# Last stage of a four-layer kernel: the last expert's rows in a third plane, and two planes summed while its pairs still run

## The edit

`back1` gets a third plane (4096 more rows, zeroed with the others). What the last expert computes is scattered to that plane: ScalarE adds 8192 to the row number of a first choice and 4096 to that of a second one, whose own number already has 4096 in it. The first two planes are loaded when the scatters of turn 34 have landed, and the third when all have. Planes one and two and the residual are added for batches 0 and 1 on VectorE after turn 37, for batch 2 after turn 38, for 3 to 5 after turn 39, and for 6 and 7 on GpSimd behind its last scatter. The third plane is then added for batch 0 on VectorE and for 1 to 7 on GpSimd. A semaphore increment that nothing waited for (`keep1`) is dropped.

```diff
-        back1 = nc.dram_tensor("back1", (2 * N, D), F32).ap()
+        back1 = nc.dram_tensor("back1", (3 * N, D), F32).ap()
+        to_third = sb("to_third", [P, CT])
-        out_sb = back0_sb
+        third_sb = out_sb = back0_sb
-                         .to_broadcast([P, N // P, 2 * D])).then_inc(s["st_zero"], 16)
+                         .to_broadcast([P, 3 * N // (2 * P), 2 * D])).then_inc(s["st_zero"], 16)
 # SyncE
             for name, before in SCATTERED4:
-                sp.wait_ge(s[name], before + 32 * TURNS4 // RING4)
+                sp.wait_ge(s[name], before + 32 * (TURNS4 - PAIRS) // RING4)
             for name, first, last in LOADS4:
                 for k in range(2):
                     sp.dma_start(back1_sb[:, k, first * TB:last * TB], back1_v[:, k, first * TB:last * TB, :]) \
                         .then_inc(s[name], 16)
+            for name, before in SCATTERED4:
+                sp.wait_ge(s[name], before + 32 * TURNS4 // RING4)
+            for name, first, last in LOADS4:
+                sp.wait_ge(s[name], 32)
+                sp.dma_start(third_sb[:, first * TB:last * TB, :], back1_v[:, 2, first * TB:last * TB, :]) \
+                    .then_inc(s[name], 16)
 # VectorE
+            nc.vector.tensor_scalar(to_third[:], mask4[:, E - 1, :], -float(N), float(2 * N), ALU.mult, ALU.add) \
+                .then_inc(s["first4"], 1)
+            def both4(*batches):
+                for b in batches:
+                    for name, first, _ in LOADS4:
+                        if b == first:
+                            v.wait_ge(s[name], 32)
+                    at = slice(b * TB, (b + 1) * TB)
+                    nc.vector.tensor_tensor(back1_sb[:, 0, at], back1_sb[:, 0, at], back1_sb[:, 1, at], ALU.add) \
+                        .then_inc(s["sum4"], 1)
+                for b in batches:
+                    v.wait_ge(s["sum4"], b + 1)
+                    at = slice(b * TB, (b + 1) * TB)
+                    nc.vector.tensor_tensor(xsum4[:, b], back1_sb[:, 0, at], res[:, at, :], ALU.add) \
+                        .then_inc(s["both4"], 1)
 # VectorE, end of turn4
+                if isinstance(n, int) and n == TURNS4 - 3:
+                    both4(0, 1)
+                if isinstance(n, int) and n == TURNS4 - 2:
+                    both4(2)
 # VectorE, behind the turns
-            add4(0)
+            both4(3, 4, 5)
+            v.wait_ge(s["both4"], 1)
+            v.wait_ge(s[LOADS4[0][0]], 48)
+            nc.vector.tensor_tensor(xsum4[:, 0], xsum4[:, 0], third_sb[:, 0:TB, :], ALU.add).then_inc(s["res4a"], 1)
             for n in range(B):
-                v.wait_ge(s[("res4a", "res4b")[n % 2]], n // 2 + 1)
+                if n == 0:
+                    v.wait_ge(s["res4a"], 1)
+                else:
+                    v.wait_ge(s["res4b"], n)
...
-                add4(n + 1)
 # ScalarE, row numbers of a turn
+                if isinstance(n, int) and n >= TURNS4 - PAIRS:
+                    for u in range(2):
+                        col = (n - TURNS4 + PAIRS) * 2 + u
+                        ins = nc.scalar.activation(back[:, p % RING4, u:u + 1], rows4[:, p % RING4, u, D:D + 1],
+                                                   ACT.Identity, bias=to_third[:, col:col + 1])
+                    ins.then_inc(s["back4"], 1)
 # GpSimd, behind the turns
-            for n in range(B):
+            g.wait_ge(s[LOADS4[-1][0]], 32)
+            for n in range(B - 2, B):
+                at = slice(n * TB, (n + 1) * TB)
+                nc.gpsimd.tensor_tensor(back1_sb[:, 0, at], back1_sb[:, 0, at], back1_sb[:, 1, at], ALU.add) \
+                    .then_inc(s["sum4b"], 1)
+            for n in range(B - 2, B):
+                at = slice(n * TB, (n + 1) * TB)
+                g.wait_ge(s["sum4b"], n - B + 3)
+                nc.gpsimd.tensor_tensor(xsum4[:, n], back1_sb[:, 0, at], res[:, at, :], ALU.add) \
+                    .then_inc(s["both4b"], 1)
+            for n in range(1, B):
                 for name, first, _ in LOADS4:
                     if n == first:
-                        g.wait_ge(s[name], 32)
-                at = slice(n * TB, (n + 1) * TB)
-                nc.gpsimd.tensor_tensor(back1_sb[:, 0, at], back1_sb[:, 0, at], back1_sb[:, 1, at], ALU.add) \
-                    .then_inc(s["sum4"], 1)
-                if n % 2 == 1:
-                    g.wait_ge(s["sum4"], n + 1)
-                    nc.gpsimd.tensor_tensor(xsum4[:, n], back1_sb[:, 0, at], res[:, at, :], ALU.add) \
-                        .then_inc(s["res4b"], 1)
+                        g.wait_ge(s[name], 48)
+                if n < B - 2:
+                    g.wait_ge(s["both4"], n + 1)
+                else:
+                    g.wait_ge(s["both4b"], n - B + 3)
+                nc.gpsimd.tensor_tensor(xsum4[:, n], xsum4[:, n], third_sb[:, n * TB:(n + 1) * TB, :], ALU.add) \
+                    .then_inc(s["res4b"], 1)
```

More of the change, by code:

```diff
@@ L72 @@
 x_proj z_proj tap0 tap_a tap_b conv_done z_silu x_silu fold eo_t eo_out fwd mult y_done inv v_copy comb gate o_proj
-res1 bn1 aggr1 dev1 rstd1 ln1 keep1 xt_t1 xt1 logits1 rt1 onehot1 cum1 rank1 slot1 place1 pos1 tags1 scat1
+res1 bn1 aggr1 dev1 rstd1 ln1 xt_t1 xt1 logits1 rt1 onehot1 cum1 rank1 slot1 place1 pos1 tags1 scat1
 plan2 table2 st_pad back2 row2a row2b row2c row2d rows_t2 x2 w_up2 w_down2 up2 relu2 down2 y2 scat2a scat2b
@@ L78 @@
 total first4 row4a row4b row4c row4d row4e merge4 back4 tanh4 share4 ld_fc_a ld_fc_b rows_t4 x4 up4 gelu4 tile4 down4 y4 scat4a scat4b scat4c
-ld_back1a ld_back1b ld_back1c ld_back1d ld_back1e shift4 passed sum4 res4a res4b ln4 ln4_half
+ld_back1a ld_back1b ld_back1c ld_back1d ld_back1e shift4 passed sum4 both4 sum4b both4b res4a res4b ln4 ln4_half
 """.split()
@@ L436, in _ @@
                     expert_weights((e + 1) % 2, e + 1)
+            back1_v = back1.rearrange("(k t p) d -> p k t d", p=P, k=3)
+            out_v = t["out"].rearrange("(t p) d -> p t d", p=P)
             for name, before in SCATTERED4:
-                sp.wait_ge(s[name], before + 32 * TURNS4 // RING4)
-            back1_v = back1.rearrange("(k t p) d -> p k t d", p=P, k=2)
-            out_v = t["out"].rearrange("(t p) d -> p t d", p=P)
+                sp.wait_ge(s[name], before + 32 * (TURNS4 - PAIRS) // RING4)
             for name, first, last in LOADS4:
@@ L1204, in shift4 @@
                                                op0=ALU.mult, op1=ALU.mult).then_inc(s["shift4"], 1)
-            def add4(n):
-                if n % 2 == 0 and n < B:
-                    v.wait_ge(s["sum4"], n + 1)
-                    at = slice(n * TB, (n + 1) * TB)
-                    nc.vector.tensor_tensor(xsum4[:, n], back1_sb[:, 0, at], res[:, at, :], ALU.add) \
-                        .then_inc(s["res4a"], 1)
-            add4(0)
+            both4(3, 4, 5)
+            v.wait_ge(s["both4"], 1)
+            v.wait_ge(s[LOADS4[0][0]], 48)
+            nc.vector.tensor_tensor(xsum4[:, 0], xsum4[:, 0], third_sb[:, 0:TB, :], ALU.add).then_inc(s["res4a"], 1)
             for n in range(B):
                 b = n % GB
-                v.wait_ge(s[("res4a", "res4b")[n % 2]], n // 2 + 1)
+                if n == 0:
+                    v.wait_ge(s["res4a"], 1)
+                else:
+                    v.wait_ge(s["res4b"], n)
                 for k in range(TB):
@@ L1264, in rows_out @@
                 if not isinstance(i, int) or i < GROUPS - 1:
-                    nc.scalar.copy(res[:, ds(i * GT + b * TB, TB), :], rows[:, b]).then_inc(s["keep1"], 1)
+                    nc.scalar.copy(res[:, ds(i * GT + b * TB, TB), :], rows[:, b])
                 a.wait_ge(s["xt_t1"], n + 1)
@@ L1397, in back4 @@
                 wait(a, s[name], before + k * 32)
-                nc.scalar.copy(back[:, p % RING4, :], rows4[:, p % RING4, :, D:D + 1].rearrange("p u a -> p (u a)")) \
-                    .then_inc(s["back4"], 1)
+                if isinstance(n, int) and n >= TURNS4 - PAIRS:
[5 more added lines that the diff above has]
+                else:
+                    nc.scalar.copy(back[:, p % RING4, :],
+                                   rows4[:, p % RING4, :, D:D + 1].rearrange("p u a -> p (u a)")) \
+                        .then_inc(s["back4"], 1)
                 wait(a, s["y4"], (n - RING4 + 1) * 2)
@@ L1432, in _ @@
             a.preload_act_table(ACT.Gelu)
+            a.wait_ge(s["first4"], 3)
             pair_rows(0, 0)
```

## What the kernel has to compute

```
x = norm(x + long_convolution(x)); x = norm(x + top1_experts(x)); x = norm(x + linear_attention(x))
# last layer
logits = xf @ w_g;  topv, topi = top_k(logits, 2);  probs = softmax over the two
h       = gelu(einsum("ecd,edh->ech", exp_batches, c_fc))
exp_out = einsum("ech,ehd->ecd", h, c_proj)
out     = einsum("nec,ecd->nd", cb, exp_out)
x = layernorm(x + out)
```

## The kernel as it stood

| what | value |
|---|---|
| median of 3 runs | 693.99 us (693.09 to 694.68) |
| profiled execution | 691.93 us, its span 690.1 us |
| mean granted clock of TensorE | 0.875 |
| PE busy | 520.4 us (75%) |
| DVE busy | 342.4 us (50%) |
| POOL busy | 323.4 us (47%) |
| ACT busy | 272.8 us (40%) |
| last scatter issued by POOL | at 657.70 us |
| first load of the planes issued | at 660.04 us |

### One profiled run, no edit

How to read it: one execution, slowest core, us unless ns; L and a number is a source line. 1 busy time by engine, 2 the same in 40 slices (tenths; PEclk the granted TensorE clock), 3 DMA queues, 4 the chain that set the end, 5 groups by cost and what they waited for, 6 DMA issues and landing times.

```text
span 690.1 us, 10622 instructions
## 1 busy us (share of the span) xinstructions
PE 520.4 (75%) x2908; PEld 425.0 (62%) x2908; DVE 342.4 (50%) x1218; ACT 272.8 (40%) x719; POOL 323.4 (47%) x345
## 2 busy tenths in 40 slices
PE   4989998979968429999916967742089999999900
PEld 2735746638548318999914756542079999999900
DVE  2237286596555523444436788662034444443336
ACT  2433244334001104555526567630034544445407
POOL 2227254475553433454520026767615554555555
PEclk9999999999989658999967788965589999999965
DMA  8699900000023141222121001111234444434175
GB/s 313 243 318 342 363 4 1 20 12 30 29 66 128 35 125 43 66 64 59 43 67 56 2 15 49 48 44 55 65 85 144 133 118 142 118 109 134 44 223 154
DMA packets 61324, 70.83 MB, mean 103 GB/s; under 512 B 7458, under 2 KB 54315, under 8 KB 60386
## 3 DMA queue, kind: packets, MB, share of 16 engines
q1 hardware_dynamic: 54146, 57.58, 27.0%
q0 software_dynamic: 7136, 12.75, 5.7%
HBM read 39.25 MB, written 33.07 MB: 105 GB/s over the span
## 4 chain that ended last, share of the span: by engine, by line
PE 58%; DVE 14%; issue 9%; POOL 8%; ACT 6%; DMA 4%; SPq 1%; POOLq 0%; DVEq 0%; ACTq 0%
PE bank L773 10%; PE bank L782 10%; PE bank L644 7%; PE bank L654 6%; PE bank L509 6%; PE bank L490 4%; PE bank L698 2%; PE bank L593 2%; POOL x_slots L1493 2%; ACT eo L1352 2%; DVE acc L817 2%; DVE prod L829 2%; PE bank L462 1%; PE bank L764 1%; DVE prod L1095 1%
## 5 line engine op out<-in xcount | busy, mean ns | idle before, releaser
L1547 POOL DMA_INDIRECT back<-kspec,back x126 | 123.7, 981 | 139.6 <-DVE kspec L1018 48.6
L782 PE MATMUL bank<-spec,folded 128*128 128x128 f32 x640 | 83.9, 275 | 0.0
L782 PEld LDWEIGHTS bank<-spec,folded 128*128 128x128 f32 x640 | 80.6, 192 | 2.0
L773 PE MATMUL bank<-km_b,spec 128*128 128x256 f32 x320 | 78.0, 388 | 1.1 <-ACT km_b L1407 1.1
L1188 DVE TENSOR_SCALAR kspec<-bank,v_sb 128x128 f32<-128x128 f32 x80 | 28.2, 352 | 86.9 <-PE bank L782 86.9
L1413 ACT ACTIVATE folded<-bank 128x512 f32<-128x512 f32 x80 | 47.8, 597 | 58.4 <-PE bank L773 58.4
L509 PE MATMUL bank<-dft,spec 128*128 128x256 f32 x256 | 61.6, 394 | 9.3 <-POOL spec L1464 9.1
L1566 POOL DMA_INDIRECT first<-res_rows,pos x32 | 31.4, 980 | 70.8 <-issue 67.9
L773 PEld LDWEIGHTS bank<-km_b,spec 128*128 128x128 f32 x320 | 58.8, 194 | 8.5 <-issue 0.9
L490 PE MATMUL bank<-eo,dft 128*128 128x512 f32 x128 | 59.3, 608 | 2.8 <-DVE conv L841 2.1
L509 PEld LDWEIGHTS bank<-dft,spec 128*128 128x128 f32 x256 | 49.3, 198 | 19.6 <-POOL spec L1464 10.3
(11 more groups left out here) (188 smaller groups left out, 924.6 us busy)
## 6 DMA issues: line engine op xcount, KB each, us to landing
second<-blank SPq DMA_DIRECT2D x1, 5280.0 KB, 23.5
first<-blank SPq DMA_DIRECT2D x1, 5280.0 KB, 38.7
gated<-first SPq DMA_DIRECT2D x40, 132.0 KB, 2.1
xs<-second SPq DMA_DIRECT2D x40, 132.0 KB, 2.3
back<-blank SPq DMA_DIRECT2D x1, 4096.0 KB, 32.9
zs<-back SPq DMA_DIRECT2D x6, 512.0 KB, 6.3
gated<-x_slots SPq DMA_DIRECT2D x23, 132.0 KB, 2.1
km_b<-in_kernel_dft SPq DMA_DIRECT2D x3, 768.0 KB, 9.7
```

The lines of the kernel that those rows point to most:

```text
L773: ins = nc.tensor.matmul(bank[4 * a + c // 2][:, (c % 2) * 2 * P:(c % 2 + 1) * 2 * P], fc[:, u, c * P:(c + 1) * P], pairT[:, a, :], start= ...
L782: ins = nc.tensor.matmul(bank[2 + k][:, 0:D], hid1[:, a, c, k * P:(k + 1) * P], proj[:, u, c, :], start=(c == 0), stop=(c == HC - 1))
L1547: nc.gpsimd.indirect_dma_start(out=dst, out_offset=bass.IndirectOffsetOnAxis(ap=back[:, q, u:u + 1], axis=0), in_=y[:, buffer, u, :], in_o ...
```

## Timing with the edit

Change in run time: -0.6%.

The changed kernel takes 689.73 us (median of 5 runs, 687.78 to 691.57), the kernel before 694.68 us beside it (median of 5, 693.09 to 694.83). The ratio is 0.994, with a 95% interval from 0.9919 to 0.996: 0.6% faster by the ratio (2.8 to 5.6 us), 4.95 us between the medians. The prediction was 690.3 us with a range from 688.3 to 692.3.

A forecast was written before the change was run, and what follows sets the result against it. The end was taken as bound by a chain behind the last scatter: loads, GpSimd's sums, VectorE's statistics, ScalarE's outputs. 2.8 + 1.7 - 1.0, with 0.55 already in it, or about 3.7 us, gave 690.3 us, range 688.3 to 692.3.

The forecast's parts named there:

- 2.8 + 1.7 - 1.0: Behind the last scatter: batch 1 ready earlier, VectorE's sum gone, less a loss to slow small operations; given as about 3.7 us.
- The first output: ScalarE's first output in the tail was to start 4.5 us earlier, at about 668.3 instead of 672.79.
- Batch 1 was to be ready: In the tail, batch 1 was to be ready at about 665.7 with the delay, against 668.5: 2.8 us.
- VectorE's sum with the residual: Between batches in the tail, VectorE was to lose its residual sum of 1.73 us, counted as 1.7.
- 14.4 us of the kernel before: ScalarE's eight batches of outputs at the end, 14.4 us, read as near what ScalarE alone needs.
- About 1 us was to be lost again: Beside GpSimd's seven adds until about 674.5, VectorE's small operations stay at 1 us instead of 0.16, returning 1 us.
- VectorE's four sums behind turn 37: After turn 37, 4 x 0.65 us against 2.27 idle put turn 38's gated result and all later scatters 0.55 later.
- The sums of batch 2: Behind turn 38, claimed hidden, as the last scatters follow each other at GpSimd's own pace.
- The two planes' loads: Loads from about 642.5 beside compute; a risk if their 4 MB held up the last scatters and VectorE's sums.
- the way to a slower kernel: Early loads hold up scatters and sums, GpSimd enters the tail some 4 us late, time 695.5; chance of slower 0.04.
- The larger zero fill: In an early stretch of the kernel, taken as free.

## Afterwards

### Why the prediction was right

The time, 689.73 us, lay 0.6 us from the 690.3 predicted. The direction, the size and the main mechanism (fewer bytes and fewer sums behind the last scatter) were right; several terms of the sum were off and made up for each other, which is luck. The main cause of the outcome is the last stage. Measured from the start of TensorE's eight 128x256 multiplications in the last turn to the end of ScalarE's last output, it took 37.45 us before and 34.07 us after, 3.38 us less; the forecast was 3.7 (its own terms, 2.8 + 1.7 - 1.0, make 3.5), and the medians differ by 4.95, with an interval of the ratio that allows 2.8 to 5.6. The larger part of the gain in these traces comes from taking the sums of the first two planes and the residual out of what follows the last loads, the rest from loading one plane there instead of two. With the old number of bytes put back and the sums left moved, this stretch took 35.16 us; with the old sums and half the bytes, 35.85 us. So the move of the sums is worth 1.8 to 2.3 us, and the bytes 1.1 to 1.6, together with the number of loads, which falls with them. Each figure is from one execution. The whole times do not separate the two parts: the ratios to the kernel before were 0.9969 and 0.9964.

Point by point:

- The first output was forecast 4.5 us earlier, and it started 4.65 us earlier: at 671.18, or 668.14 when the 3.04 us are taken off by which the whole last turn came later in the profiled execution, against 672.79 before. Of its two terms one was too large and the other too small. Batch 1 was to be ready 2.8 us earlier. It was ready 2.13 us earlier (669.42, or 666.38, against 668.51), because GpSimd's last scatter ended 1.09 us later instead of 0.55, and GpSimd then waited 0.36 us for the load of batch 1, which had no place in the forecast. Taking VectorE's sum with the residual out from between the batches was to give 1.7 us. From the start of batch 1's statistics to the first output it took 1.63 us (669.55 to 671.18) instead of 4.25 (668.54 to 672.79), 2.62 less: besides the sum of 1.73 us, VectorE's operation on 128x4 elements in that place took 0.16 us instead of 0.98.
- The 1.73 us were what the sum took beside a GpSimd addition, not what a VectorE addition in that place must cost. With three of the last additions put back between the batches, each took 0.69 us, as it began just ahead of a GpSimd addition or found GpSimd idle, the first output came only 0.62 us later, and the stretch took 31.75 us instead of 34.07. ScalarE's outputs then followed each other without a pause and took 12.75 us. So the 14.4 us of the kernel before were not near what ScalarE alone needs, as the prediction read them, and the changed kernel, with 15.69, leaves more of it open.
- About 1 us was to be lost again behind the first output, because GpSimd's seven last additions would run without a pause until about 674.5 and hold up VectorE's small operations. Right in size (1.27 us were given back), mostly wrong in cause. VectorE's tiny operation on 128x4 elements did take 1.28 us, twice, beside a GpSimd addition and 0.16 alone, but the kernel before had two of 1.20 as well. 0.87 of the 1.27 us lie between the first output and the second, because GpSimd did not run without a pause: it stood still for 0.36 and 1.95 us, as the load of batches 2 and 3 landed 7.1 us after the first issue. Its additions ended at 678.74, or 675.70. The forecast had counted one addition too many (seven of 1.26 us from 665.7, though the first of them ends there), which hid part of this.
- VectorE's four sums behind turn 37 were to delay the gated result and the scatters by 0.55 us. This term was too small and its mechanism only part of it. The gated result came 0.19 us late. In addition, and unforeseen, the last scatters took 1.24, 0.98, 1.10 and 1.50 us on GpSimd instead of 0.98 each, and the load behind them was issued 1.16 us late. With VectorE's sums left out all four took 0.98 us again, and the stretch took 33.04 us, so the sums beside the scatters cost about 1 us. The sums of batch 2 were called hidden, as the scatters follow each other at GpSimd's own pace. The pauses between the scatters did stay at 0.30 us, but that pace was not fixed: the scatter beside batch 2's sums took 1.24 us.
- The two planes' loads beside the last turns did not hold up the scatters: with these loads in place and no sums on VectorE the scatters took 0.98 us. So the way to a slower kernel that the prediction named did not open.
- Twelve sums on VectorE are cheap only ahead of GpSimd's additions. With those of batches 0 to 2 moved behind the last turn, six sums took 1.5 us each beside GpSimd's, and the stretch took 36.42 us, 2.35 more. That the first batches' sums stand between the last turns is a needed part of the gain.
- The larger zero fill was taken as free. Its store landed 38.4 us after its issue instead of 32.9. No run isolated it. With the larger fill and the same granted clock as before in the early stretches (0.93 from 25 to 50 us, 1.00 from 100 to 150), the kernel without VectorE's early sums began its last turn at 650.36 instead of 649.76, so 0.60 us is what the fill can have cost there. The change of the whole time (4.95 us between the medians) is not smaller than that of the last stage (3.38 us); its interval, from 2.8 us, leaves room for a cost of that size.

The Trainium skill, page "SBUF — State Buffer", section "Who interferes with whom", says that a VectorE instruction with two inputs in SBUF contends with a GpSimd instruction that reads SBUF. The traces agree: two-input additions on VectorE took 0.62 to 0.69 us away from GpSimd's additions or begun just ahead of one, and up to 1.5 to 1.8 us beside them, and the scatters went from 0.98 to as much as 1.50 us.

### What to carry to other kernels

Work that does not depend on the last result can be split off by giving the late results a place of their own; what is then left behind the last landing sets the end, so count there both the bytes and the additions. Put the early sums where both engines that could contend have slack, since two-input additions on VectorE and GpSimd's work lengthen each other, and don't take a duration measured beside a busy neighbour as the price of an operation. Set two traces side by side from a landmark just ahead of the change: here the spans differed by 0.4 us while the stage had lost 3.38.

### What was not expected of the hardware

- GpSimd's indirect scatters are lengthened by VectorE's additions: 1.24, 1.10 and 1.50 us beside them, 0.98 without, in the same kernel with the sums left out.
- Loads do not land in proportion to their bytes. With 2 MB in five loads, the third, which completes the first MB, landed between 6.1 and 7.6 us after the first issue in five kernels; with 4 MB in ten loads the same batches' data landed after 9.2 to 9.6 us. Holding the last two back gave 6.1, against 6.3 for one kernel that held nothing back; whether loads in flight share the engines stays open.
- The last stage's own length and the whole time are not equally well known: executions of one kernel differ by 3 to 7 us (685.63 to 691.80 in ten of one of them), more than most steps of this study. So the kernel with three additions back on VectorE, 2.32 us shorter in its last stage, had the ratio 0.9938 (0.9913 to 0.9963) to the kernel before, and the changed kernel 0.994 (0.9919 to 0.996).
